# Reordering VectorE's gate codes in the graph stage and the order of the weight loads in a GNN + mixture-of-experts kernel

**Profiler page.** How to read it: one execution, slowest core, us unless ns; L and a number is a source line. 1 busy time by engine, 2 the same in 40 slices (tenths; PEclk the granted TensorE clock), 3 DMA queues, 4 the chain that set the end, 5 groups by cost and what they waited for, 6 DMA issues and landing times.

```text
span 745.6 us, 24807 instructions
## 1 busy us (share of the span) xinstructions
PE 715.8 (96%) x6295; PEld 692.9 (93%) x6311; DVE 627.7 (84%) x3778; ACT 443.5 (59%) x1508; POOL 450.1 (60%) x555
## 2 busy tenths in 40 slices
PE   7999999998699999999999999999999999999995
PEld 5999999997299999999999999999999999999995
DVE  6999999998888888888888888888788888877773
ACT  7999999995054444444444444444444444445994
POOL 4477777777645555555554555555567666664886
PEclk9999999999699999999999999999999999999998
DMA  5455555531422313133153432434752325462563
GB/s 167 128 154 154 154 155 152 150 116 56 134 75 85 121 37 102 39 100 100 37 165 114 150 108 92 148 101 128 219 161 83 98 64 153 132 202 68 97 120 42
DMA packets 46356, 86.89 MB, mean 117 GB/s; under 512 B 11024, under 2 KB 14864, under 8 KB 46272
## 3 DMA queue, kind: packets, MB, share of 16 engines
q1 hardware_dynamic: 29232, 55.47, 25.7%
q0 software_dynamic: 17040, 30.47, 14.4%
HBM read 183.76 MB, written 19.33 MB: 272 GB/s over the span
## 4 chain that ended last, share of the span: by engine, by line
PE 73%; DVE 20%; ACT 3%; issue 2%; DMA 1%; POOLq 0%; POOL 0%; SPq 0%; DVEq 0%; ACTq 0%
PE bank L1344 19%; PE bank L1321 18%; PE bank L1353 15%; PE bank L1329 15%; DVE xstat L770 3%; DVE ystat L785 3%; DVE rows_s L834 3%; PE bank L1307 2%; DVE rows_s L865 2%; PE bank L1287 2%; DVE mv L778 1%; DVE top L857 1%; DVE mv L792 1%; DVE coef L814 1%; ACT root L635 1%
## 5 line engine op out<-in xcount | busy, mean ns | idle before, releaser
L724 ACT ACTIVATE h_a<-bank,w1a 128x128 f32<-128x128 f32 x512 | 146.1, 368 | 245.1 <-PE bank L1321 245.1
L592 POOL DMA_INDIRECT out_rows<-y_s,xin x128 | 125.8, 983 | 159.4 <-DVE y_s L1145 149.2
L1153 DVE TENSOR_SCALAR h_b<-bank,w1b 128x128 f32<-128x128 f32 x512 | 144.2, 345 | 26.1 <-PE bank L1329 26.1
L559 POOL DMA_INDIRECT routed_rows<-rows_s,place_i x128 | 123.6, 965 | 59.5 <-issue 29.6
L575 POOL DMA_INDIRECT xin<-routed_rows,place_in x128 | 125.2, 978 | 44.1 <-issue 44.1
L1344 PE MATMUL bank<-w2a,h_a 128*128 128x128 f32 x1024 | 135.8, 276 | 2.4 <-issue 2.2
L1321 PE MATMUL bank<-xT,w1a 128*128 128x128 f32 x1024 | 135.3, 275 | 0.4 <-ACT xT L734 0.4
L1353 PE MATMUL bank<-w2b,h_b 128*128 128x128 f32 x1024 | 135.3, 275 | 0.3 <-DMA w2b<-in_w 0.3
L1329 PE MATMUL bank<-xT,w1b 128*128 128x128 f32 x1024 | 135.3, 275 | 0.0
L1344 PEld LDWEIGHTS bank<-w2a,h_a 128*128 128x128 f32 x1024 | 124.6, 192 | 3.6 <-issue 3.0
L1321 PEld LDWEIGHTS bank<-xT,w1a 128*128 128x128 f32 x1024 | 124.6, 192 | 0.7 <-ACT xT L734 0.7
(11 more groups left out here) (159 smaller groups left out, 1279.5 us busy)
## 6 DMA issues: line engine op xcount, KB each, us to landing
w2a<-in_w SPq DMA_DIRECT2D x128, 320.0 KB
w2b<-in_w SPq DMA_DIRECT2D x128, 320.0 KB
w1a<-in_w SPq DMA_DIRECT2D x128, 258.0 KB
w1b<-in_w SPq DMA_DIRECT2D x128, 258.0 KB
x_in<-in_x SPq DMA_DIRECT2D x32, 256.0 KB
adj_in<-in_adj SPq DMA_DIRECT2D x32, 256.0 KB
w2x<-in_w SPq DMA_DIRECT2D x7, 320.0 KB
routed_rows<-rows_s,place_i POOLq DMA_INDIRECT x128
```

Source lines behind the costliest of these rows:

```text
L559: pool.indirect_dma_start(out=routed, out_offset=bass.IndirectOffsetOnAxis(ap=place_i[:, r, b:b + 1], axis=0), in_=rows_s[:, r, b, :].bitc ...
L592: pool.indirect_dma_start(out=out, out_offset=bass.IndirectOffsetOnAxis(ap=xin[:, r, META_ID:META_ID + 1].bitcast(I32), axis=0), in_=y_s[: ...
L724: last = nc.scalar.activation(h_a[:, p, k * P:(k + 1) * P], ps_ha[p][:, k * P:(k + 1) * P], ACT.Relu, bias=b1[:, H + k:H + k + 1])
L1153: last = nc.vector.tensor_scalar(h_b[:, p, k * P:(k + 1) * P], ps_hb[p][:, k * P:(k + 1) * P], w1b_s[p][:, H + k:H + k + 1], 0.0, ALU.add, ...
```

**Old kernel.**

| | before |
|---|---|
| median of 3 runs | 748.39 us (746.74 to 748.92) |
| profiled execution | 747.79 us, span 745.6 us |
| PE busy over the span | 715.8 us (96%) |
| DVE busy | 627.7 us (84%) |
| ACT busy | 443.5 us (59%) |
| POOL busy | 450.1 us (60%) |
| 30 to 180 us (graph stage): PE, DVE, ACT busy | 145.69, 143.60, 139.12 of 150 us |
| 222 to 680 us (expert stage): PE, DVE, ACT busy | 455.48, 385.14, 220.15 of 458 us |

**Computes.**

```python
def gnn(x, adj, W_rel, b_rel, W_root, gamma, beta):
    h = layer_norm(x, gamma, beta)
    agg = einsum('bij,bjh->bih', adj, h)
    conv = einsum('bkh,ho->bko', agg, W_rel) + b_rel + einsum('bkh,ho->bko', h, W_root)
    return x + relu(conv)

def ffn(x, Wg, bg, W1, b1, W2, b2):
    gate_scores = einsum('bsd,ed->bse', x, Wg) + bg
    topk_scores, topk_idx = top_k(gate_scores, 2)
    topk_probs = softmax(topk_scores)
    combine = sum(topk_probs[..., None] * one_hot(topk_idx, 8), axis=-2)
    for e in range(8):
        h = relu(einsum('bsd,hd->bsh', x, W1[e]) + b1[e])
        out += combine[..., e:e + 1] * (einsum('bsh,dh->bsd', h, W2[e]) + b2[e])

x = x + gnn(layernorm(x), adj, ...)
x = x + ffn(layernorm(x), ...)
```

**Patch.** In the graph stage VectorE computes the two powers of two (`powers_of_two`) ahead of the variances, and code, gap and `hot` (`codes`, `meta_gap`, `buckets`) between the variances and the next step's reciprocal. `codes` and `buckets` thus move from the next step (lag 3) to the end of their own (lag 2). In the expert stage SyncE issues the second layers' loads of tile c+1 ahead of both first layers' loads of tile c+2.

```diff
@@ SyncE, step_b
                 if first or second:
                     (a, new_a, b, new_b), (a2, new_a2, b2, new_b2) = read_table(t, c)
-                if first:
-                    load_w1a(t, c + 2, a, new_a)
                 if second:
                     load_w2a(t, c + 1, a2, new_a2)
                     load_w2b(t, c + 1, b2, new_b2)
                 if first:
+                    load_w1a(t, c + 2, a, new_a)
                     load_w1b(t, c + 2, b, new_b)
@@ VectorE
-            def meta_gate(t, c):
+            def powers_of_two(t, c):
                 r = c % RING
-                nc.vector.tensor_tensor(rows_s[:, r, :, META_GAP], top8[:, :, 1], top8[:, :, 0], ALU.subtract)
                 dve.wait_ge(which_ready, num(t, c) + 1)
                 nc.vector.tensor_tensor(bits[:, :, :], one_i[:, :, :], rows_s[:, r, :, META_BEST:META_BEST + 2].bitcast(U32),
                                         ALU.logical_shift_left).then_inc(bits_ready, 1)
+
+            def meta_gap(t, c):
+                nc.vector.tensor_tensor(rows_s[:, c % RING, :, META_GAP], top8[:, :, 1], top8[:, :, 0], ALU.subtract)
@@ VectorE, step
                 if x_too or y_too:
                     recip(t, c, x_too, y_too)
-                now(codes, 3)
                 if x_too or y_too:
                     shifts(t, c, x_too, y_too)
-                now(buckets, 3)
                 now(x_stats, -2)
...
                 now(find, 2)
                 if y_too:
                     meta_norm(t, c)
+                now(powers_of_two, 2)
                 if x_next or y_now:
                     vars_(t, c, x_next, y_now)
-                now(meta_gate, 2)
+
+                now(codes, 2)
+                now(meta_gap, 2)
+                now(buckets, 2)
```

**Predicted.** The graph stage was taken as bound by VectorE's chain of waits, 5.37 us per step. 1.2 us from VectorE's order and 0.3 us from the loads made about 1.5 us: 746.9 us, range 745.2 to 748.6.

**Outcome.** About level: a run takes 0.29% less time than it did.

| | before | after |
|---|---|---|
| median of 20 runs each | 748.76 us | 746.75 us |
| ratio of after to before, 95% interval | | 0.9971 (0.9958 to 0.9983) |
| profiled execution, span | 747.79 us, 745.6 us | 746.78 us, 744.6 us |
| graph stage: fifth to last reciprocal of the stage | 24.34 to 185.37: 161.03 us | 24.10 to 186.05: 161.95 us |
| first layer a of the first tile starts at | 206.65 us | 206.32 us |

The change made the kernel 0.29% faster, 2.2 us by the ratio (1.3 to 3.1). The last row of the table is read from the starts of the first layer a: on an undisturbed stretch they lie 3.68 us apart, and whatever a pair has beyond that is summed.

The account below looks back on a forecast made before the run.

Parts of the forecast that it names:

- weights are never short but for 0.3 us: Expert stage: TensorE lacks weights for only 0.3 us, so earlier second-layer loads can give back that and no more.
- VectorE's order gains 1.2 us: Graph stage: some 26 steps bound by VectorE each gain a net of about 0.045 us, 1.2 us in sum.
- the 0.08 to 0.13 us forecast: Graph stage: delay from powers of two put ahead of the variances, leaving VectorE's list 0.05 to 0.10 us shorter.
- The slack of 0.21 us: Graph stage, before the change: TensorE's rank matmul ends at 117.38, VectorE's reading of the ranks starts at 117.59.
- the loop through the rank: Graph stage: VectorE begins to wait for TensorE's rank, taking back part of the gain; net about 0.045 us per step.
- The case for slower: Expert stage: first-layer loads queued behind second-layer ones reach TensorE late, 27 changes at 0.2 us, 752 us; chance 0.06.

**Why the time lay in the range and the reasons did not hold.**

**The main cause.** The kernel became faster because the second layers' weights are issued ahead of the first layers'. With this order alone the kernel was 2.8 us faster (1.9 to 3.8). In the trace before, the second layers, layer a above all, start late at several changes of expert, 4.2 us in all, since their weights were issued too shortly ahead: in one place 2.68 us before the layer ahead of it in the tile begins, and 3.60 us with the new order, where nothing is late. In the old order SyncE came to these loads only behind that of w1a, ahead of which it waited 117 times from 222 to 680 us, 91.1 us in all, for ScalarE to finish with a tile's first layer a. With the reloads left out altogether no tile was late and the kernel was 4.9 us faster, which shows that the late starts come from the reloads. Counted from 222 us on, the late tiles sum to 3.6 to 5.1 us in the four profiles with the old order and to 0.9 and 3.3 us in the two with the new one: single executions vary by more than a microsecond, so the size of the gain is taken from the times.

**Step that failed: weights are never short but for 0.3 us.** The prediction took the one row that names a weight load (0.3 us for w2b) as all that TensorE waits for weights, and so allowed the loads' order 0.3 us. That term measured 2.8 us. The 2.2 us beside it, which the view of waits put down to "issue", were weights too. These loads are conditional, with a transfer only where the expert changes, and the view named one as releaser at a single late start. Even the rows together were short of the truth: the spacing of the tiles showed 4.2 us.

**Step that failed: VectorE's order gains 1.2 us.** The sum was 26 steps at 0.045 us, what would be left of a list 0.05 to 0.10 us shorter when VectorE begins to wait for the rank. The order lost instead: with it alone the kernel was 1.5 us slower (0.4 to 2.6). The mechanism was seen rightly: the rank becomes late for VectorE, and the loop takes back the gain. Its size was wrong. The powers of two delay the path by more than the 0.08 to 0.13 us forecast: from the last index search to the reciprocal it is 0.85 us in place of 0.70, so that VectorE's own list is shorter by 0.04 us per step, not 0.05 to 0.10. The slack of 0.21 us between the rank matmul's end and the reading, of which 0.03 us was to remain, was gone at once: the reading now starts 1.26 us behind the reciprocal instead of 1.45, and where it waits it starts 0.03 us behind the matmul's end, so that 0.18 us could be used and 0.19 was. So the loop left nothing of the gain: two steady steps took 10.73 us after the change, and 10.72 to 10.75 before. With TensorE's rank matmuls moved ahead of its convolution, the wait went and the steady steps took 5.32 to 5.33 us instead of 5.40 and 5.33 in turn, against 5.36 to 5.37 before. So the loop through the rank is shown as the cause in the steady steps.

**What was missed beside it.** A few steps became longer by 0.2 to 0.3 us with VectorE's new order, so that the stage took 0.9 us more between its fifth and its last reciprocal. In one of them, of 5.82 us in the profile after the change (5.62 before), the second variance instruction takes 0.38 us instead of 0.17 and ends at 46.08 us, just ahead of the end of a GpSimd scatter at 46.11; when the reading of the ranks, and with it the scatters, was moved 0.7 us later, nearly every step was hit so and took 5.51 us. The first full step and one at the end of the stage lost 0.2 to 0.3 us; the trace shows a wait of 0.23 us for the rank in the first, and with the rank matmuls ahead of the convolution both were back at 5.38 and 4.97 us. The other long steps were not followed up.

**Why the sum came out near.** Forecast were 1.2 us from VectorE and 0.3 us from the loads, 746.9 us in all; measured alone were -1.5 and 2.8 us, a sum of 1.3 us, and 2.2 us (1.3 to 3.1) for both together, 746.75 us. Two errors of opposite sign met in the range, which was luck. In the two profiles VectorE's loss doesn't reach the next stage: the first expert tile started 0.33 us earlier after the change (206.32 against 206.65 us) although the stage's last reciprocal came 0.68 us later. The expert stage waits for the scatters and for the gathers behind them. The last scatter began 0.42 us later (196.99 against 196.57), but took 0.96 us instead of 1.66. That says nothing of other executions: with VectorE's order alone it took 1.16 us.

**The case for slower was half right.** The prediction named as its counter-case that the first layers' weights, now queued behind the second layers', arrive late, at 27 changes. They do, but only where changes follow each other closely: at three places in the profile after the change. This is the largest late start of all, SyncE's issues and TensorE's next first layer a:

```profile
529.13 0.34 SPq L436 DMA_DIRECT2D w2a<-in_w  x1
529.80 0.34 SPq L443 DMA_DIRECT2D w2b<-in_w  x1
530.41 0.34 SPq L423 DMA_DIRECT2D w1a<-in_w  x1
...
536.36 1.13 PE L1324 MATMUL bank<-xT,w1a 128*128 128x128 f32 x8 [1.40 <-issue]
```

The load of w1a is the third of a row; the layer starts 5.95 us after its issue and the tile is 1.95 us late, where the same place cost 0.88 us ahead of the second layer a before. So the new order frees single changes and, in this profile, pays part back in clusters: it still has 3.4 us of late tiles. With the loads' order alone its profile had 0.9 us, with 0.5 us at that place. Each of these is one execution, and why the two differ is open.

**What to carry to other kernels.**

Read whether an engine is short of data from the spacing of equal work, not only from rows that name a load: a wait that the profile calls "issue" can be a conditional transfer. A cheap test is to leave the transfers out and see whether the gaps go. And when a reorder shortens one engine's list, move up as well what this list reads from another engine, since the slack there is spent twice: the reader comes earlier, and the step that feeds it gets shorter.

**What the runs showed of the hardware.**

A VectorE instruction can be held up during a GpSimd scatter. A variance instruction (tensor_scalar, fp32, 128x8) that takes 0.16 or 0.17 us otherwise takes 0.38 to 0.39 us when it starts 0.54 or 0.55 us into a GpSimd scatter of 0.96 us, and ends 0.02 to 0.04 us ahead of the scatter's end; this was so at 23 steps of the run with the ranks read later, and at one step each in three other profiles. Started 0.25 us into a scatter, as in most steps of the change, it is not delayed, nor at 0.40 us (one step of the change) or 0.52 us (one step of the run with the ranks read later). The Trainium skill, page "SBUF — State Buffer", section "Who interferes with whom", says that VectorE in a 2-port mode, which tensor_scalar can enter, and GpSimd share a port pair that one of them holds for a whole instruction while the other blocks. The delay fits that rule, but the times fit it in part only: the instruction ends just ahead of the scatter's end and not behind it, and the first half of a scatter doesn't delay it. If the ports are the cause, the scatter as the profile draws it doesn't hold them over its whole length. That the ports are the cause was not tested by a run of its own.
